# An expert loop regrouped: units of two or three tiles, weights as the stationary operand

**Trace summary.** How to read it: one execution, slowest core, us unless ns; L and a number is a source line. 1 busy time by engine, 2 the same in 40 slices (tenths; PEclk the granted TensorE clock), 3 DMA queues, 4 the chain that set the end, 5 groups by cost and what they waited for, 6 DMA issues and landing times.

```text
span 860.2 us, 17726 instructions
## 1 busy us (share of the span) xinstructions
PE 802.8 (93%) x3892; PEld 659.5 (77%) x3893; DVE 396.0 (46%) x826; ACT 318.6 (37%) x780; POOL 323.7 (38%) x371
## 2 busy tenths in 40 slices
PE   5899999349999999999999999999999999999993
PEld 5778788248888888888888888888888888888882
DVE  4786774995222723263452272222362227226321
ACT  3555647203222622262352262222352226226321
POOL 4335253724112551246272254112173126414621
PEclk9999999759999999999999999999999999999997
DMA  8523453403611281119145128111136122811211
GB/s 279 182 90 131 156 214 123 171 0 106 250 24 24 72 286 32 24 24 329 24 178 176 26 85 279 24 24 28 33 134 219 24 32 92 267 24 24 36 25 24
DMA packets 28512, 92.48 MB, mean 108 GB/s; under 512 B 3344, under 2 KB 3344, under 8 KB 24400
## 3 DMA queue, kind: packets, MB, share of 16 engines
q1 hardware_dynamic: 19104, 68.44, 21.6%
q0 software_dynamic: 9392, 23.86, 13.1%
HBM read 262.95 MB, written 18.09 MB: 327 GB/s over the span
## 4 chain that ended last, share of the span: by engine, by line
PE 85%; DVE 6%; issue 2%; POOL 1%; ACT 0%; DVEq 0%; ACTq 0%; POOLq 0%
PE bank L626 46%; PE bank L644 23%; PE bank L484 7%; PE bank L526 4%; PE bank L509 3%; PE bank L541 1%; DVE work L1070 1%; POOL wout L422 1%; DVE bn L890 0%; DVE resid L964 0%; PE bank L606 0%; DVE bn L968 0%; DVE probs L1152 0%; DVE rows L925 0%; DVE wout L1113 0%
## 5 line engine op out<-in xcount | busy, mean ns | idle before, releaser
L626 PE MATMUL bank<-win,rowsT 128*128 128x512 f32 x1740 | 430.4, 397 | 0.9 <-DVE rowsT L1170 0.9
L626 PEld LDWEIGHTS bank<-win,rowsT 128*128 128x128 f32 x1740 | 318.5, 188 | 64.2 <-DVE rowsT L1170 1.1
L644 PE MATMUL bank<-wout,gT 128*128 128x512 f32 x864 | 222.4, 399 | 0.0
L1176 DVE TENSOR_TENSOR work<-bank,work 128x256 f32<-128x256 f32 x145 | 61.3, 423 | 282.4 <-ACT work L826 277.3
L644 PEld LDWEIGHTS bank<-wout,gT 128*128 128x128 f32 x864 | 154.1, 188 | 33.1 <-DVE gT L1180 6.0
L826 ACT ACTIVATE work<-bank 128x256 f32<-128x256 f32 x145 | 56.0, 386 | 321.1 <-PE bank L626 321.1
L407 POOL COPY sink_pool<-ones 128x1 f32<-128x1 f32 x119 | 21.9, 188 | 284.7 <-ACT sink_act L811 280.8
L396 POOL TENSOR_TENSOR wout<-raw_out,wout 128x1024 fp32r<-128x1024 f32 x30 | 94.0, 3150 | 33.3 <-ACT wout L756 28.4
L1180 DVE TENSOR_TENSOR gT<-bank,gT 128x256 fp32r<-128x256 f32 x144 | 60.0, 417 | 60.4 <-ACT gT L831 60.4
L1162 DVE TENSOR_TENSOR win<-raw_in,win 128x2048 fp32r<-128x2048 f32 x28 | 72.7, 2596 | 22.7 <-ACT win L756 22.7
L831 ACT ACTIVATE gT<-bank 128x256 fp32r<-128x256 f32 x144 | 54.9, 381 | 71.5 <-PE bank L484 71.5
(11 more groups left out here) (149 smaller groups left out, 632.2 us busy)
## 6 DMA issues: line engine op xcount, KB each, us to landing
raw_in<-w_in SPq DMA_DIRECT2D x152, 1024.0 KB
raw_out<-w_out SPq DMA_DIRECT2D x152, 512.0 KB
raw_in<-ctx_cols SPq DMA_DIRECT2D x4, 1024.0 KB, 5.4
raw_in<-ctx_rows SPq DMA_DIRECT2D x4, 1024.0 KB, 6.3
out<-resid POOLq DMA_DIRECT2D x4, 1024.0 KB, 5.1
xn_rows<-raw_out SPq DMA_DIRECT2D x14, 256.0 KB, 2.1
resid<-x SPq DMA_DIRECT2D x1, 2048.0 KB, 11.5
resid<-x SPq DMA_DIRECT2D x2, 512.0 KB, 3.8
```

Source lines behind the costliest of these rows:

```text
L626: mm = pe.matmul(b_h[c][:], rowsT[0][:, s, k, :], win[:, v, c, k * CF:(k + 1) * CF], start=(m == 0), stop=(m == 3 * KD - 1))
L644: mm = pe.matmul(b_y[:], gT[c % 2][:, s, k, :], wout[:, v, c, k * D:(k + 1) * D], start=(c == 0 and m == 0), stop=(c == CHUNKS - 1 and m = ...
L1176: dve.tensor_tensor(gated[c % 2], b_h[c][:, CG:CF], silus[c % 2], ALU.mult).then_inc(g_done, 1)
```

**Old kernel.**

| | us |
|---|---|
| median of 3 runs | 862.01 (860.87 to 864.21) |
| profiled execution, span | 860.2 |
| TensorE busy | 802.8 (93%) |
| VectorE / ScalarE / GpSimd busy | 396.0 / 318.6 / 323.7 |
| share of TensorE in the chain that ended last | 85% |

**Task.**

```python
x = x + xattn(layernorm(x), ctx, mask)       # 4 batches, 512 keys each, softmax
y = layernorm(x)                             # 2048 tokens x 512
logits = y @ router_weight.T                 # 8 experts
top_vals, top_idx = top_k(logits, 2)
gates = softmax(top_vals)
for each expert e with gate column g:
    h = y @ w_in[e].T                        # 2048 features: halves a and b
    a, b = split(h, 2)
    acc += g[:, None] * ((silu(a) * b) @ w_out[e].T)
out = x + acc + bias
```

**Change tried.** The expert loop no longer takes one tile at a time but a unit of two or three tiles (`NP = 3`) of one expert. In `up` the roles of the operands are exchanged: a weight block of 128 features is stationary, and the 256 or 384 tokens of the unit move. The result has features in its partitions, so the gated product goes into `down` without a transpose. In the inner loop the high half of a weight block is stationary for two matmuls in a row, the low half for one. The gates are no longer sorted: they are stored beside the rows in DRAM (`DX = D + E`) and come with the gather. Every expert has a fixed range of places, at least one unit each; the plan is one word per unit, made on VectorE. All experts' weights are loaded in a fixed order. A unit gathers, transposes and splits three tiles, also where it has two, and adds its output by three scatter-adds, each waiting for the one before. The square roots of the layer norms are computed as Exp(-0.5 Ln) with a shorter refinement, and GpSimd no longer splits two of the first expert's `win` chunks.

```diff
-            def up(t, c):
-                if c == 0:
-                    pe.wait_ge(xT_ready, t + 2)
-                pe.wait_ge(win_ready[c], t + 2)
-                pe.wait_ge(g_done, 4 * t + c + 1)
-                m = 0
-                for k in range(KD):
-                    for s, v in PASSES:
-                        mm = pe.matmul(b_h[c][:], rowsT[0][:, s, k, :], win[:, v, c, k * CF:(k + 1) * CF],
-                                       start=(m == 0), stop=(m == 3 * KD - 1))
-                        m += 1
-                mm.then_inc(h_ready, 1)
-
-            def g_turn(t, c):
...
-                transposes(b_gT[c % 2], gated[c % 2], KS).then_inc(gT_done, 1)
-
-            def down(t, c):
...
-                for k in range(KS):
-                    for s, v in PASSES:
-                        mm = pe.matmul(b_y[:], gT[c % 2][:, s, k, :], wout[:, v, c, k * D:(k + 1) * D],
...
+            def x_turn(u):
+                pe.wait_ge(xT_ready, NP * u)
+                pe.sem_inc(order, 1)
+                for j in range(NP):
+                    pe.wait_ge(gathered[j], 16 * u + 16)
+                    if j == 1:
+                        pe.wait_ge(g_done, FB * u + 1)
+                    transposes(b_xT[j], xrows[:, j, 0:D], KD).then_inc(xT_done, 1)
+
+            def up(u, p, n, e):
+                c, s = divmod(p, KS)
+                pe.wait_ge(xT_ready, NP * u + NP)
+                pe.wait_ge(win_ready[c], 2 * e + 2)
+                pe.sem_inc(order, 1)
+                pe.wait_ge(g_done, FB * u + p + 1)
+                for half in range(2):
+                    m = 0
+                    for k in range(KD):
+                        at_f = k * CF + half * CG + s * P
+                        for v, w in ((HI, HI), (LO, HI), (HI, LO)):
+                            mm = pe.matmul(b_h[p % 2][half][:, 0:n * P], win[:, w, c, at_f:at_f + P], xT[:, v, k, 0:n * P],
+                                           start=(m == 0), stop=(m == 3 * KD - 1))
+                            m += 1
+                    mm.then_inc(h_ready, 1)
+
+            def down(u, p, n, e):
+                c, s = divmod(p, KS)
+                pe.wait_ge(gT_ready, FB * u + p + 1)
+                pe.wait_ge(wout_ready[c], 2 * e + 2)
+                if p == 0:
+                    pe.sem_inc(order, 1)
+                    pe.wait_ge(y_copied, NP * u + NP)
+                for j in range(n):
+                    for m, (v, w) in enumerate(PASSES):
+                        mm = pe.matmul(b_y[j][:], gT[p % 2][:, v, j * P:(j + 1) * P], wout[:, w, c, s * D:(s + 1) * D],
+                                       start=(p == 0 and m == 0), stop=(p == FB - 1 and m == 2))
+                mm.then_inc(y_part, 1)
...
+            def unit(u, n, e):
+                for p in range(FB):
+                    up(u, p, n, e)
+                    if p:
+                        down(u, p - 1, n, e)
+                x_turn(u + 1)
+                down(u, FB - 1, n, e)
...
+            with pe.Fori(0, UNITS) as u:
+                now = unit_word(pe, u)
+                with pe.If(live_in(pe, now) != 0):
+                    e = expert_in(pe, now)
+                    with pe.If(triple_in(pe, now) != 0):
+                        unit(u, 3, e)
+                    with pe.Else():
+                        unit(u, 2, e)
+                    pe.sem_inc(order, 1)
...
+                for j in range(NP):
+                    if j:
+                        pool.wait_ge(y_added, 16 * (NP * u + j) + 16)
+                        pool.sem_inc(order, 1)
+                    pool.wait_ge(y_copied, NP * u + NP + j + 1)
                     pool.sem_inc(order, 1)
...
+                    pool.indirect_dma_start(out, bass.IndirectOffsetOnAxis(idx_to[:, j:j + 1], 0), y_rows[:, j, :], None,
+                                            compute_op=ALU.add).then_inc(y_added, 16)
...
-                act.activation(ve[:, 1, cols], ve[:, 0, cols], ACT.Sqrt).then_inc(rs_sqrt, 1)
+                act.activation(ve[:, 1, cols], ve[:, 0, cols], ACT.Ln).then_inc(rs_log, 1)
+                act.wait_ge(rs_log, r + 1)
+                act.activation(ve[:, 2, cols], ve[:, 1, cols], ACT.Exp, scale=-0.5).then_inc(rs_guess, 1)
...
+            def x_lo(u):
+                for j in range(NP):
+                    dve.wait_ge(xT_hi, NP * u + j + 1)
...
+            def y_out(u):
+                dve.wait_ge(y_part, FB * u + FB + 2)
+                dve.wait_ge(y_added, 16 * NP * u + 16)
+                dve.sem_inc(order, 1)
+                for j in range(NP):
+                    dve.tensor_scalar(y_rows[:, j, :], b_y[j][:], gate_of[:, bass.ds(NP * u + j, 1)], None, ALU.mult).then_inc(y_copied, 1)
```

More of the change, by code:

```diff
@@ L138, in xattn_moe_kernel @@
         eq_et = tables[:, 6, :, :]
[L139 to L142, removed]
+        dense_et = dense.rearrange("p t e -> p e t")
+        small = rows[:, 1, 0:5 * TT]
+        plan_space = probs[0:1, :, :].rearrange("p h d -> p (h d)")
+        ended, ended_2 = (plan_space[:, i * NU * E:(i + 1) * NU * E].rearrange("p (u e) -> p u e", e=E) for i in range(2))
+        above = plan_space[:, 2 * NU * E:2 * NU * E + E * SPAN].rearrange("p (e t) -> p e t", e=E)
+        VECTORS_AT = 2 * NU * E + E * SPAN
+        expert, begin, end_2, ahead, is_last, is_triple, is_turn, is_live, word = (
+            plan_space[:, VECTORS_AT + i * NU:VECTORS_AT + (i + 1) * NU] for i in range(9))
+        TALLY_AT = VECTORS_AT + 9 * NU
+        n_tiles, n_units, odd, ends, ends_2 = (plan_space[:, TALLY_AT + i * E:TALLY_AT + (i + 1) * E] for i in range(5))
+        assert TALLY_AT + 5 * E <= 2 * D
         ctx_raw = [raw_in[:, 2, :].rearrange("p (k m) -> p k m", k=KD),
@@ L304, in _ @@
[L304 to L318, removed]
@@ L319, in _ @@
-            used = sp.snap(sp.value_load(in_use[0:1, 0:1], min_val=1, max_val=SLOT_TILES))
-            loads = sp.snap(32 * used + 64)
-            sp.wait_ge(y_added, 16 * used + 16)
+            sp.wait_ge(dense_ready, 1)
+            sp.dma_start(xn_tiles[:, :, D:DX], dense).then_inc(dense_stored, 16)
+            for e in range(1, E):
+                for c in range(CHUNKS):
+                    sp.wait_ge(win_ready[c], 2 * e)
+                    sp.sem_inc(order, 1)
+                    load_win(c, e)
+                    sp.wait_ge(wout_ready[c], 2 * e)
+                    sp.sem_inc(order, 1)
+                    load_wout(c, e)
@@ L322, in _ @@
+            sp.wait_ge(plan_ready, 1)
+            used = sp.snap(sp.value_load(in_use[0:1, 0:1], min_val=E, max_val=UNITS))
+            sp.wait_ge(y_added, sp.snap(16 * NP * used + 16))
             sp.sem_inc(order, 1)
             for c in range(CHUNKS):
-                sp.wait_ge(raw_sem[c], loads)
+                sp.wait_ge(win_in[c], 16 * E)
+                sp.wait_ge(wout_in[c], 16 * E)
                 sp.sem_inc(order, 1)
@@ L409, in gather, with wout_lo @@
[L409 to L412, removed]
-                                        bass.IndirectOffsetOnAxis(idx[:], 0)).then_inc(gathered, 16)
-            def first_wout_lo(c):
-                pool.wait_ge(wout_hi[c], 1)
-                lo_of(c).then_inc(wout_ready[c], 1)
-            for c in range(TOP_K):
-                pool.wait_ge(tile_found, c + 1)
-                pool.tensor_tensor(tile_hot[:, c * TT:(c + 1) * TT, 0, :], tile_is,
-                                   marks[:, 0, c, :].unsqueeze(2).to_broadcast((P, TT, SLOTS_T)), ALU.mult).then_inc(token_hot, 1)
+            def wout_lo(c, k, e):
+                pool.wait_ge(wout_hi[c], e + 1)
+                pool.sem_inc(order, 1)
+                half = slice(k * D, (k + 1) * D)
+                pool.tensor_tensor(wout[:, LO, c, half], raw_out[:, c, half], wout[:, HI, c, half], ALU.subtract).then_inc(wout_ready[c], 1)
@@ L461, in _ @@
-            with pool.Fori(0, SLOT_TILES) as t:
-                live = pool.snap(pool.value_load(plan[0:1, 3, bass.ds(t, 1)], min_val=0, max_val=1))
-                with pool.If(live != 0):
-                    tile(t)
-            used = pool.snap(pool.value_load(in_use[0:1, 0:1], min_val=1, max_val=SLOT_TILES))
-            pool.wait_ge(gathered, 16 * used + 32)
+            pool.wait_ge(dense_stored, 16)
+            pool.wait_ge(tokens_ready, 2)
+            gather(0, 0)
+            for c in range(CHUNKS):
+                for k in range(KS):
+                    wout_lo(c, k, 0)
@@ new lines, in _ @@
+            pool.wait_ge(plan_ready, 1)
+            with pool.Fori(0, UNITS) as u:
+                now = unit_word(pool, u)
+                with pool.If(live_in(pool, now) != 0):
+                    after = unit_word(pool, u + 1)
+                    gather(pool.snap(u + 1), place_in(pool, after))
+                    with pool.If(turn_in(pool, now) != 0):
+                        next_e = pool.snap(expert_in(pool, now) + 1)
+                        for c in range(CHUNKS):
+                            for k in range(KS):
```

(183 more changed lines are left out.)

411 lines of the change are left out of this document (152 added, 259 removed).

**Outcome.** New time over old: 1.0431, so slower.

The changed kernel takes 899.3 us (897.74 to 900.86), beside 863.1 us for the kernel before in the same session: a ratio of 1.0431, 95% interval 1.0401 to 1.0461, so it is slower by some 36 us. The profiled execution has a span of 898.8 us against 860.2, a difference of 38.6.

What follows compares the result with a forecast made beforehand. The prediction took TensorE to bound the expert loop. From 862 us it took 1 off for matmuls, added 10 for stalls and 10 at the end, and took 6 off for the start: 875, leaned up to 878, range 844 to 930.

Steps and rivals of the forecast that it cites:

- The start: Ahead of the expert loop: no GpSimd `win` split during routing and no table switches, less a longer plan, save 6 us.
- GpSimd no longer splits weights during routing: In routing: without GpSimd's `win` splits, a VectorE step of 0.30 us no longer takes 8.92; part of 6 us saved.
- the square roots no longer switching ScalarE's tables: Counted with the routing gain: the square roots stop switching tables; no size of its own, part of 6 us saved.
- The end: After the loop: three scatter-adds one after the other, 4.9 us each to landing, where there was one; 10 us more.
- The loop: Expert loop: matmul work about even, 32 us saved against 31 paid, plus an estimated 10 us of stalls at turns.
- 1 saved in matmuls: TensorE's work in the loop: removed g transposes save 32 us, costlier `up` and extra x transposes take 31.
- 10 lost in stalls: At turns in the loop: a unit's x split and the three-part y copy show, an estimated 10 us.
- The overhead of a matmul: In `up`: 18 ns beyond the columns, kept at every width, giving 125 and 178 ns a matmul.
- the 425 forecast: `up` in the whole loop: 3,072 narrower matmuls, 288 + 137 = 425 us, against 399 before.
- 32 us of g transposes: In the expert loop: the change removes the transposes of g, 36 tiles x 0.88 = 32 us saved.
- The repeated weight block: In `up`: using weights twice saves nothing, as before also did so and still had a load for every matmul.
- The units: In the expert loop: 16 units guessed, 4 of them of three tiles, which sets the count of `up` matmuls.

**Why the direction was right and the size was not.**

The kernel became slower by about 36 us, 863.1 to 899.3; 878 had been forecast from 862, a loss of 16. **The main cause lies at the two ends of the expert loop, not in its matmuls**: in the profiled executions the loop starts 14.0 us later, what follows it is 18.0 us longer, and the loop itself only 6.6 us. Three costs make up some 33 of the 36 us: the wait for the last stores ahead of routing (12.7 us when it was moved), empty loop passes (8.3 us when they were taken out) and two more scatter-adds, one behind the other, at the end (12 us in the trace). With the first two mended (VectorE's wait for the last residual stores moved behind the plan, no empty loop passes) the kernel took 879.5 us, and, with only the first of a unit's three tiles added into the output as well, 865.1 us, within 3.5 us of the time before in that session (861.6). Against the sum of the forecast, 875 us, the start is 20 us off and the end 8, while the loop came out 2 us better. That the kernel with the first two costs mended comes near the 878 us forecast is partly luck: its start still loses 1.6 us where 6 saved were counted, and in the loop the matmuls cost less and the stalls more than forecast.

**The start: 6 us saved were forecast, 14 us were lost. This is the step that failed.** The forecast counted that GpSimd no longer splits weights during routing, and that was right: a routing step that took 8.92 us takes 0.30, and the way from the first routing step to the end of the matmuls that place the tokens fell from 33.8 us (159.62 to 193.43) to 22.6 (172.98 to 195.55). It also counted on the square roots no longer switching ScalarE's tables. The table loads ahead of the loop did fall from 12 to 1, but little came of it: with the wait below moved, routing began at 158.8 us against 159.6. Inside the loop 15 loads of 1.28 us came in, one before the first silu of every unit; none of them lies on the chain of waits. Two things were not counted.
- The routing tables moved into the residual buffer, so VectorE now waits, before its first routing step, until the residual rows have been stored. The store takes 10.70 us, and routing starts at 172.98 us instead of 159.62. Only the stores of batches that the tables don't touch were still running: with the wait for these moved behind the plan the kernel took 886.6 us, 12.7 less, and the loop started at 203.16 us instead of 215.62. That still is 1.6 us later than before: the second thing takes all that the faster routing saves. A buffer that is reused brings the waits of its old contents with it, and the forecast had not followed the tables' new place.
- From the last of the matmuls that place the tokens to the first loop matmul it is 20.1 us instead of 8.2 (193.43 to 201.60 before). On that way now lie a store of the gates (3.28 us in the chain), the gather of three tiles, and a gap of 4.66 us before TensorE's first matmul, whose 48 matmuls then take 8.49 us instead of 6.01 in a later unit. None of these was taken out by itself. The granted clock was 0.50, that is 1.2 GHz, from 216 to 220 us, after TensorE had stood still for 4.66 us; it had been 0.50 just before the gap too, from 208 to 211 us. That the gap is the fetch of instructions queued behind weight loads was tried and fell: with those loads held back it was still 4.05 us, counted from the end of the last x split. Before, the first `up` stood ahead of the loop; its 12 matmuls, some 2.9 us, may have covered a part of such a gap, which was not tried.

**The end: 10 us were forecast, 18 were lost.** The two further scatter-adds were right, and slightly under-sized: each begins 6.0 us after the one before it, 12 us in all (with both left out the end was 12.8 us shorter). What the forecast missed is that the loop is now laid out for 24 passes, of which these inputs use 15. Nine empty passes at 0.95 us each run after the last real one; before there were three of 39. With 15 passes the time from the last scatter-add's issue to the end fell from 17.4 to 8.8 us, and the kernel took 891.0 us, 8.3 less.

**The loop: 9 us lost were forecast (1 saved in matmuls, 10 lost in stalls), 6.6 were lost.** The sum came out near for partly wrong reasons.
- The overhead of a matmul was taken as 18 ns at every width. It was 13 ns at 256 columns and 14 at 384 (120 and 174 ns each). `up` took 9 x 8 x 2.87 + 6 x 8 x 4.18 = 407 us instead of the 425 forecast (some 13 of these 18 us are the overhead, some 5 the guessed number of units), against 399 before, and TensorE's work in the loop fell by 10.6 us, from 645.4 to 634.8, instead of by 1. The page "TensorE: Matmul & The Clock Gate" of the Trainium skill, section "Back-to-back issue gap", gives columns / 2.4 + 2.5 ns for the gap of an isolated matmul when warm, by which the estimate for 256 columns would be 109 ns; the trace has 120.
- TensorE, which had not stood still once in 645 us, now stands still for 17.2 us: 8.7 at nine ends of units, where the split of three x tiles outlasts `down`, 7.6 at five turns to another expert, where VectorE splits weights and copies y before it multiplies the next g (the gated product), and 0.9 in smaller gaps. The forecast named both places and set 10 us.
- So the 32 us of g transposes were indeed removed, and came back as 8 us of `up`, 4 us of x transposes (15 x 1.31 against 36 x 0.44), 2.5 us of slow first matmuls, 17 us of standing still, and a rest of 6 us that was not followed up. Some 4 us of it, an estimate, can be the slower start of each of 14 later units (the first 48 matmuls of one take 6.01 us instead of 2 x 2.87).

**The repeated weight block.** The forecast said that it saves nothing, since the kernel before also used a stationary block twice in a row and had a load for every matmul. That was right: with the inner order turned back the kernel took 897.9 us, 24 matmuls took 2.87 us either way, and there are 2,880 loads for 2,880 matmuls in both.

**The units.** 9 of two tiles and 6 of three, not 12 and 4 as guessed; it is worth some 5 us in `up`.

**What to carry to other kernels.**

When a change regroups a loop, cost its two ends with the same care as its body: follow each array that was moved to another buffer and ask what still reads that buffer, and count the loop's passes that do no work after the last one that does. A saving inside a loop that is bound by one engine counts only as far as that engine doesn't begin to wait: larger units save instructions, but put more work (three splits, three copies, three chained stores) between one unit and the next. A narrower moving operand needs its own duration; the 18 ns of overhead found at 512 columns were 13 at 256.

**What was not expected of the hardware.**

- The overhead of an fp32r matmul beyond its columns (counted at 2.4 GHz, one a cycle) was 18 ns at 512 columns, 14 at 384 and 13 at 256, that is 231, 174 and 120 ns a matmul, with a weight load for every one of them.
- VectorE steps can be held for the length of a whole run of GpSimd work. A step of the plan that reads two arrays of SBUF took 10.50 us (201.94 to 212.44 us) beside eight of GpSimd's `wout` splits (202.56 to 212.39), and 0.17 when it came ahead of them; in the kernel before a routing step took 8.92 us beside two `win` splits of GpSimd, 8.95 us. The page "SBUF — State Buffer" of the Trainium skill, section "SBUF: two separate sides", says that the port pair shared by the two is an exclusive lock, held for the whole instruction, and that the loser blocks fully; both traces agree that it blocks, but here it stood through eight and two GpSimd instructions, not one. Not every step is held: in the changed kernel three x splits, which read one operand from PSUM, took 0.69 us each beside the `wout` splits, as they do elsewhere.
- An empty pass of the loop, a load of the unit's word and a branch, took 0.95 us at the end of the program.
- TensorE stood still for 4 to 5 us (4.05 to 4.74 in the chains of waits of the runs) before the first matmul of a loop that begins with a load of the unit's word and branches on it, with weight loads running and without. In the kernel before, where an `up` stands ahead of the loop, no such gap is seen. The cause is open.
